# A recommendation tower on one core: relay of the interaction matrix by DMA, the dense part early, the last block in halves, and two per-piece operations done bank by bank

## The chip, the cores and the metric

One core of a Trainium2 chip runs the whole kernel. The metric is the device time in microseconds (us) of one execution. Three executions of the kernel before gave 201.75 us in the median (201.68 to 206.88).

## The reference

512 samples; each has 26 ids and a row of 256 dense features. Cut to what matters:

```
e   = rows of 26 tables at ids                       # (512, 26, 64)
x   = LN(r_dense_t @ Wd.T)                           # (512, 128)
y   = LN(e @ Ws.T)                                   # (512, 26, 128)
y   = LN(mix of the 26 features into 32 by Wsi)      # (512, 32, 128), norm over the 32
T   = [x ; y]                                        # 33 rows of 128
Z   = T @ T.T, lower triangle -> 528 numbers
z   = LN(Z @ Wl.T), first 384 columns
h   = relu([z, r_dense_t] @ W_top1 + b_top1)         # 512 wide
h   = relu(h @ W_top2 + b_top2)                      # 256 wide
out = h @ W_top3                                     # (512, 1)
```

LN is a layer norm with scale and offset. All is float32.

## The kernel before, in words

**Tiling.** The 512 samples are four blocks of 128 and sixteen pieces of 32 (`NPIECE`; `PPB` = 4 pieces a block). GpSimd gathers the table rows with 104 indirect DMAs (L238), 6 or 7 for a piece, back to back and waiting for nothing. Each engine's instruction order is written out by hand, as one loop over i; at a given i the engines work on piece i in the front half and on piece i-1 in the back half.

**One loop on TensorE, in order:** `weigh(i)` (L266, the norm's sums of squares by a Gram matrix, into pV), `embed(i-1)` (L291, into the two banks of pY), then whatever upper work falls in this loop, `mix(i)` (L281, into pU), `turn(i+1)` (L256, transposes), more upper work, `interact(i-1)` (L307, Z into pZ). Each engine runs strictly in this order, so an instruction that waits holds all that is behind it.

**Between them.** VectorE: `row_variance` (prod L655, rvar L662), `fold(i-2)` (L690, raises the semaphore z_fold), `rows_scaled` (L669), `variance(i-1)` (tvar L676), `scaled(i-1)` (trs L680, T L682). ScalarE: `low_columns(i-2)` (L525), `row_deviation` (L496), `squares(i-1)` (t L514), `deviation` (L518), `sums` (L502), `turned(i+1)` (L491), `biased(i)` (L507, writes the bias into both banks of pY for the next embed; it waits for `scaled(i-1)`).

**Upper work of a block of 128 samples** runs while later pieces go through. When the four pieces of block k are folded into zf, at loop 4(k+1)+1, TensorE's `relay(k)` (L318, L323) moves the Z entries from four 32-partition strips into 128 partitions by 48 matmuls with slices of the identity, the copies go to z9 (ScalarE, L530) and zr (VectorE `relaid`, L698), and `linear(k, 0)` and in the next loop `linear(k, 1)` multiply by Wl (L335, L336). Then `squares_summed` (L345, 4 products with ones), `upper_deviation` (L540), `upper_norm` (urs L703, zn L705), `first_layer` (L353, 3 chunks of z and 2 chunks of the dense input, 20 products), `second_layer` (L361) and `answer` (L368), a loop or so apart. The last block's upper work has no pieces beside it.

**Set-up** of weights runs inside loops 0 to 4: `dense_turned` and `dense_sums` in 0, `weight_rows` and `shift_rows` in 2, `single_rows` in 3, `offsets_folded` in 4.

**SyncE's queue** loads the inputs (L219), then wl, w1 (five DMAs, L225) and w2 as `r_done` counts 1, 2 and 3 pieces turned, and at the end stores the output (L229). Nothing else goes through it.

Of the kernel before, what the change touches and what calls it, by code (L numbers as in the profile page):

```python
# [11 lines left out]
P = 128  # L12
# [10 lines left out]
NK = 5  # L23
# [38 lines left out]
def build(nc, tables, index, consts, hi, small, ws_t, wsi_rows, dense_t, wd_t, wl, wlx, w1, w2, out):  # L62
# [3 lines left out]
    with ExitStack() as ctx:  # L66
# [21 lines left out]
        w1_sb = sb("w1_sb", [P, NK, H1])  # L88
# [54 lines left out]
        T = sb("T", [P, B, NCOL])  # L143
        zf = sb("zf", [P, 2, BG, FC])


        zr = sb("zr", [P, QC, P])
        z9 = sb("z9", [P, B])
        usq = sb("usq", [P, UO // P, P])
        usd = sb("usd", [P, P])  # L150
        urs = sb("urs", [P, P])
        zn = sb("zn", [P, USED // P, P])
        b1p = sb("b1p", [P, H1 // P])
        h1 = sb("h1", [P, H1 // P, P])
        h2 = sb("h2", [P, H2 // P, P])
# [23 lines left out]
        m_done, m_sb, n_done, n_sb = map(sem, ["m_done", "m_sb", "n_done", "n_sb"])  # L179
        l_done, l_sq, q_done, l_std, l_inv, l_sb = map(sem, ["l_done", "l_sq", "q_done", "l_std", "l_inv", "l_sb"])  # L180
        h1_done, h1_sb, h2_done, h2_sb, o_done, o_sb, out_done = map(
            sem, ["h1_done", "h1_sb", "h2_done", "h2_sb", "o_done", "o_sb", "out_done"])
# [6 lines left out]
        def first_upper(k):  # L189
            return PPB * (k + 1) + 1  # L190

        LOOPS = first_upper(NBLK - 1) + 4
        TURN_X, SHIFT, SINGLE, FOLD = 0, 2, 3, 4

# [19 lines left out]
        def _(sp):  # L214
            for dst, src, done in [(idx_in[:], index, ld_index), (ws_sb[:], ws_t, ld_ws), (const[:], consts, ld_const),
                                   (wsi_sb[:], wsi_rows, ld_wsi), (cols[:], small, ld_cols),
                                   (dense_sb[:], dense_t, ld_dense), (wd_sb[:], wd_t, ld_wd), (hi_sb[:], hi, ld_hi),
                                   (wlx_sb[:], wlx, ld_wlx)]:
                sp.dma_start(dst, src).then_inc(done, 16)  # L219
            sp.wait_ge(r_done, 1)  # L220
            sp.dma_start(wl_sb[:], wl).then_inc(ld_wl, 16)
            sp.wait_ge(r_done, 2)
            for c in range((USED + DENSE) // P):
                first = P * c if P * c < USED else P * c + UO - USED
                sp.dma_start(w1_sb[:, c, :], w1[first:first + P, :]).then_inc(ld_w1, 16)  # L225
# [18 lines left out]
        def _(pe):  # L244
# [50 lines left out]
            def interact(i):  # L295

                pe.wait_ge(t_scaled, i + 1)
                if i >= 1:
                    pe.wait_ge(z_fold, i)
                if i >= PPB and i % PPB == 0:  # L300
                    pe.wait_ge(n_sb, i // PPB)
                if i >= PPB + 1 and i % PPB == 1:
                    pe.wait_ge(l_std, i // PPB)
                for g in range(NG):
                    for s in range(4):
                        t = PS * i + 4 * g + s
# [4 lines left out]
            def relay(k):  # L311

                pe.wait_ge(z_fold, PPB * (k + 1))
                if k >= 1:
                    pe.wait_ge(o_sb, k)
                for s in range(4):
                    for r in range(2):
                        got = mm(pZ[PJ * r:PJ * (r + 1), SIDE + BG * s:SIDE + BG * (s + 1)],  # L318
                                 ident[:, PJ * s:PJ * (s + 1)], zf[:, k % 2, :, r], start=True, stop=True)
                got.then_inc(n_done, 1)  # L320
                for s in range(4):
                    for r in range(4):
                        got = mm(pM[PJ * r:PJ * (r + 1), P * s:P * (s + 1)], ident[:, PJ * s:PJ * (s + 1)],  # L323
                                 zf[:, k % 2, :, SC + QC * r:SC + QC * (r + 1)].rearrange("p g c -> p c g"),
# [3 lines left out]
            def linear(k, part):  # L328
# [4 lines left out]
                for m in range(2 * part, 2 * part + 2):  # L333
                    for c in range(QC):
                        mm(pM[:, P * m:P * (m + 1)], wg[:, c, P * m:P * (m + 1)], zr[:, c, :], start=c == 0, stop=False)  # L335
                    got = mm(pM[:, P * m:P * (m + 1)], w9c[:, P * m:P * (m + 1)], z9[:, samples(k)],  # L336
                             start=False, stop=True)
                got.then_inc(l_done, 1)

            def squares_summed(k):  # L340

                pe.wait_ge(l_sq, k + 1)
                pe.wait_ge(z_fold, min(NPIECE, PPB * (k + 1) + 1))
                for m in range(UO // P):
                    got = mm(pZ[:, SIDE:SIDE + P], ones[:], usq[:, m, :], start=m == 0, stop=m == UO // P - 1)  # L345
                got.then_inc(q_done, 1)

            def first_layer(k):
                pe.wait_ge(l_sb, k + 1)
                for m in range(H1 // P):  # L350
                    for c in range(NK):
                        rhs = zn[:, c, :] if c < USED // P else dense_sb[:, c - USED // P, samples(k)]
                        got = mm(pM[:, P * m:P * (m + 1)], w1_sb[:, c, P * m:P * (m + 1)], rhs,  # L353
                                 start=c == 0, stop=c == NK - 1)
                got.then_inc(h1_done, 1)

            def second_layer(k):
                pe.wait_ge(h1_sb, k + 1)
                for m in range(H2 // P):
                    for c in range(H1 // P):  # L360
                        got = mm(pM[:, P * m:P * (m + 1)], w2_sb[:, c, P * m:P * (m + 1)], h1[:, c, :],  # L361
                                 start=c == 0, stop=c == H1 // P - 1)
                got.then_inc(h2_done, 1)

            def answer(k):
                pe.wait_ge(h2_sb, k + 1)
                for c in range(H2 // P):
                    got = mm(pM[0:1, 256:256 + P], view["w3"][:, c:c + 1], h2[:, c, :],  # L368
                             start=c == 0, stop=c == H2 // P - 1)
                got.then_inc(o_done, 1)  # L370

# [19 lines left out]
            def shift_rows():  # L391
# [3 lines left out]
                pe.wait_ge(xsum_sb, 1)  # L395
# [10 lines left out]
            def offsets_folded():  # L406

                pe.wait_ge(w9_ready, 1)
                pe.wait_ge(ld_w1, 16 * NK)
# [8 lines left out]
            nc.tensor.transpose(pV[:, 0:P], wsc[:], ident).then_inc(wscT_done, 1)  # L418
            pe.wait_ge(fills_ready, 1)
# [5 lines left out]
            pe.wait_ge(wscT_sb, 1)  # L425
            mm(pV[:, 0:P], wscT[:], wscT[:], start=True, stop=True).then_inc(gram_done, 1)
# [3 lines left out]
            for i in range(LOOPS):  # L430
# [6 lines left out]
                if i == TURN_X:  # L437
                    dense_turned()
                if i == SHIFT:
                    shift_rows()  # L440
                if i == SINGLE:
                    single_rows()
                if i == FOLD:
                    offsets_folded()
                for k in range(NBLK):
                    if i == first_upper(k):
                        if k == 0:
                            pe.wait_ge(b1_ready, 1)
                        relay(k)
                    if i == first_upper(k) + 1:  # L450
                        linear(k, 1)
                    if i == first_upper(k) + 2:
                        if k == 0:
                            pe.wait_ge(w1_ready, 1)
                        first_layer(k)
                    if i == first_upper(k) + 3:
                        if k == 0:
                            pe.wait_ge(ld_w2, 16)
                        second_layer(k)
# [6 lines left out]
                if i == TURN_X:  # L466
                    dense_sums()
                for k in range(NBLK):
                    if i == first_upper(k):
                        if k == 0:  # L470
                            pe.wait_ge(wg_ready, QC)
                        linear(k, 0)
                    if i == first_upper(k) + 1:
                        squares_summed(k)
                    if i == first_upper(k) + 3:
                        answer(k)
                if 0 <= i - 1 < NPIECE:
                    if i == 1:
                        pe.wait_ge(xcol_sb, 1)
                    interact(i - 1)  # L480

        @block.scalar
        def _(act):
# [36 lines left out]
            def low_columns(i):  # L520
                act.wait_ge(z_done, i + 1)
                k, g = i // PPB, NG * (i % PPB)
                if k >= 2 and i % PPB == 0:
                    act.wait_ge(m_done, k - 1)
                a.copy(zf[:, k % 2, g:g + NG, :],  # L525
                       pZ[:, 0:SIDE].rearrange("p (g n) -> p g n", n=NCOL)[:, :, 0:FC]).then_inc(z_low, 1)

            def single_columns(k):
                act.wait_ge(n_done, k + 1)
                a.copy(z9[0:64, samples(k)], pZ[0:64, SIDE:SIDE + P]).then_inc(n_sb, 1)  # L530
# [360 lines left out]
```

## Time and profile before

| | |
|---|---|
| median of three executions | 201.75 us |
| the profiled execution's own time | 203.01 us |
| its span, first to last instruction | 201.2 us |
| mean granted TensorE clock | 0.924 of full speed |
| busy: TensorE 79%, its weight loads 61% | VectorE 55%, ScalarE 40%, GpSimd 50% |
| gather DMAs issued | 3.3 us to 133.9 us |

A window row gives the length of a stretch, then for each engine its busy time and in brackets the number of instructions, the granted clock (1.00 is 2.4 GHz), the mean share of the DMA engines, and GB/s. A timeline row begins with start and length in us. SPq is SyncE's queue; its rows are the time that issuing a DMA takes the engine, not the transfer.

### The profile page before, as it was taken

The numbers are of one execution on the slowest core, as the hardware profiler recorded it, in microseconds if no ns is written. First come the engines' busy times: TensorE is split into PE (matmuls) and PEld (weight loads), VectorE is DVE, ScalarE is ACT, GpSimd is POOL, SyncE is SP. The second block draws the span as 40 slices with busy tenths as digits, with TensorE's granted clock in tenths as the row PEclk, the third lists the DMA queues.
The fourth block names the chain that finished last, engine by engine and source line by source line (L and its number), as shares of the span: only waits on it lengthen the run. The fifth ranks groups of instructions, "written<-read, shape, count | busy, mean of one in ns | idle before, by whom it ended". The sixth has DMA issues, their size and how long they took to land.

```text
span 201.2 us, 5323 instructions
## 1 busy us (share of the span) xinstructions
PE 158.6 (79%) x2297; PEld 123.4 (61%) x2297; DVE 110.5 (55%) x222; ACT 81.4 (40%) x173; POOL 100.3 (50%) x108
## 2 busy tenths in 40 slices
PE   0690596695399599889988997998899798769474
PEld 0280454443178388778857884977688677459473
DVE  3359705884988673775658286628647681520300
ACT  2020243538253842734564363266444535310121
POOL 3778777777777777777777777760000000000000
PEclk9997558999669999999999997899999969969999
DMA  5516128411111111111111111110000000000000
GB/s 143 158 26 232 27 52 267 130 30 28 26 29 27 31 29 27 27 31 21 31 27 30 30 30 29 27 29 0 3 3 0 5 3 0 0 3 3 0 0 0
DMA packets 5945, 8.02 MB, mean 40 GB/s; under 512 B 2177, under 2 KB 3329, under 8 KB 5794
## 3 DMA queue, kind: packets, MB, share of 16 engines
q0 software_dynamic: 3328, 3.41, 8.8%
q1 hardware_dynamic: 2594, 4.27, 6.4%
q8 instruction: 18, 0.29, 0.7%
q14 instruction: 5, 0.04, 0.1%
HBM read 7.67 MB, written 0.00 MB: 38 GB/s over the span
## 4 chain that ended last, share of the span: by engine, by line
PE 55%; DVE 25%; ACT 12%; issue 5%; DMA 2%; SPq 1%
PE pM L353 10%; PE pM L335 8%; PE pV L266 7%; DVE T L682 6%; PE pU L281 5%; PE pZ L307 5%; PE pY L291 5%; PE pM L323 4%; DVE tvar L676 4%; ACT t L514 3%; DVE rvar L662 2%; PE pR L256 2%; DVE prod L655 2%; ACT pY L507 2%; PE pY L422 2%
## 5 line engine op out<-in xcount | busy, mean ns | idle before, releaser
L238 POOL DMA_INDIRECT rows<-in_tables,idx x104 | 100.1, 962 | 34.3 <-issue 31.4
L655 DVE TENSOR_TENSOR prod<-pV,rows 128x192 f32<-128x192 f32 (+1 forms) x32 | 10.5, 369 | 32.7 <-PE pV L266 32.7
L281 PE MATMUL pU<-wexp,rows 128*64 128x192 f32 (+4 forms) x256 | 22.2, 320 | 5.5 <-DVE rows L669 5.5
L281 PEld LDWEIGHTS pU<-wexp,rows 128*64 128x64 f32 x256 | 18.7, 147 | 11.3 <-DVE rows L669 5.8
L266 PE MATMUL pV<-gram,rowsT 64*128 64x64 f32 x208 | 17.4, 298 | 5.6 <-ACT rowsT L491 5.6
L676 DVE TENSOR_REDUCE tvar<-t 128x32 f32<-128x1024 f32 x16 | 19.5, 1220 | 3.9 <-ACT t L514 2.9
L291 PE MATMUL pY<-uT,wsg 64*128 64x512 f32 x64 | 20.1, 680 | 1.0 <-ACT pY L507 1.0
L307 PE MATMUL pZ<-T 128*32 128x34 f32 x1024 | 13.5, 200 | 9.1 <-DVE T L682 4.7
L507 ACT COPY pY<-bias 128x1024 f32<-128x1024 f32 x16 | 16.3, 1019 | 10.5 <-DVE bias L780 7.2
L266 PEld LDWEIGHTS pV<-gram,rowsT 64*128 64x128 f32 x208 | 15.2, 204 | 8.1 <-issue 7.5
L682 DVE TENSOR_TENSOR T<-pY,trs 128x1024 f32<-128x1024 f32 x16 | 19.6, 1224 | 0.6
L307 PEld LDWEIGHTS pZ<-T 128*32 128x32 f32 x1024 | 11.5, 110 | 12.8 <-issue 7.4
L335 PE MATMUL pM<-zr,wg 128*128 128x128 f32 x128 | 17.3, 278 | 0.8 <-DVE zr L698 0.8
L335 PEld LDWEIGHTS pM<-zr,wg 128*128 128x128 f32 x128 | 15.6, 192 | 3.6 <-issue 2.3
L496 ACT ACTIVATE rsd<-rvar,eps 128x7 f32<-128x7 f32 (+1 forms) x16 | 4.8, 300 | 30.8 <-DVE rvar L662 30.8
L514 ACT ACTIVATE t<-pY 128x1024 f32<-128x1024 f32 x16 | 16.1, 1009 | 1.5 <-PE pY L291 1.4
L353 PEld LDWEIGHTS pM<-zn,w_sb 128*128 128x128 f32 x96 | 13.1, 207 | 6.0 <-issue 3.8
L353 PE MATMUL pM<-zn,w_sb 128*128 128x128 f32 x96 | 14.9, 296 | 2.0 <-DVE zn L705 2.0
L502 ACT COPY uT<-pU 128x512 f32<-128x512 f32 x16 | 9.3, 584 | 10.1 <-PE pU L281 10.0
L518 ACT ACTIVATE tsd<-tvar,eps 128x32 f32<-128x32 f32 x16 | 5.1, 321 | 16.1 <-DVE tvar L676 16.1
L256 PE MATMUL pR<-const,rows 128*128 128x128 f32 (+1 forms) x56 | 10.4, 306 | 0.0
L353 PE MATMUL pM<-dense_sb,w_sb 128*128 128x128 f32 x64 | 10.0, 279 | 0.0
(104 smaller groups left out, 209.0 us busy)
## 6 DMA issues: line engine op xcount, KB each, us to landing
rows<-in_tables,idx POOLq DMA_INDIRECT x104, 2.4
w_sb<-in_w SPq DMA_DIRECT2D x5, 256.0 KB
wl_sb<-in_wl SPq DMA_DIRECT2D x1, 1024.0 KB, 4.9
dense_sb<-in_dense_t SPq DMA_DIRECT2D x1, 512.0 KB, 5.4
w_sb<-in_w SPq DMA_DIRECT2D x1, 512.0 KB, 4.0
const<-in_consts SPq DMA_DIRECT2D x1, 247.0 KB, 3.2
wsi_sb<-in_wsi_rows SPq DMA_DIRECT2D x1, 208.0 KB, 3.3
wd_sb<-in_wd_t SPq DMA_DIRECT2D x1, 128.0 KB, 5.3
```

The costliest lines, as they stand in the source:

```text
L238: pool.indirect_dma_start(out=rows[:, g, :], out_offset=None, in_=tables, in_offset=bass.IndirectOffsetOnAxis(ap=idx[:, g:g + 1], axis=0), ...
L266: got = mm(pV[:, 512 * h + D * j:512 * h + D * (j + 1)], rowsT[D * h:D * (h + 1), i % 2, P * j:P * (j + 1)], gram[D * h:D * (h + 1), :], s ...
L281: got = mm(pU[D * h:D * (h + 1), PJ * a:PJ * (a + w)], rows[:, chunk(i, c), :], wexp[:, c, k:k + w, :], start=n == 0, stop=n == len(both[0 ...
L291: got = mm(pY[:, 512 * h:512 * (h + 1)], wsg[D * h:D * (h + 1), :], uT[D * h:D * (h + 1), :], start=False, stop=True, skip_group_check=True)
L307: got = mm(pZ[PJ * s:PJ * (s + 1), NCOL * g:NCOL * (g + 1)], T[:, t, SC:], T[:, t, :], start=True, stop=True)
L335: mm(pM[:, P * m:P * (m + 1)], wg[:, c, P * m:P * (m + 1)], zr[:, c, :], start=c == 0, stop=False)
L353: got = mm(pM[:, P * m:P * (m + 1)], w1_sb[:, c, P * m:P * (m + 1)], rhs, start=c == 0, stop=c == NK - 1)
L507: a.copy(pY[:].rearrange("p (h n) -> p h n", h=2), bias[:].unsqueeze(1).to_broadcast([P, 2, SB * PJ])).then_inc(y_bias, 1)
L514: a.activation(t2[:].rearrange("p s q -> p (s q)"), pY[:], ACT.Square).then_inc(t_sq, 1)
L655: got = v.tensor_tensor(prod[:, h:m:2, :], pV[:, 512 * h:512 * h + D * n].rearrange("p (c d) -> p c d", d=D), rows[:, c:c + 2 * n - 1:2, : ...
L676: v.tensor_reduce(out=tvar[:], in_=t2[:], op=ALU.add, axis=AX.X).then_inc(t_var, 1)
L682: v.tensor_tensor(T[:, PS * i:PS * (i + 1), SC:], pY[:].rearrange("p (s q) -> p s q", q=PJ), trs[:].unsqueeze(2).to_broadcast([P, PS, PJ]) ...
```

## The change

1. **The first three blocks are relayed by DMA.** `relay` and its two copies go for blocks 0 to 2 (`NRELAY` = 3). In their place SyncE, once z_fold shows a block complete, issues 24 DMAs SBUF to SBUF on its one queue: 8 into z9 (32 partitions x 128 bytes) and 16 into zr (32 partitions x 512 bytes). `linear(b, 0)` on TensorE waits for all 24 (`relayed[b]`), and sits between `embed` and `mix` of loop p+3, where p is the last piece of the block; `linear(b, 1)` follows in the same loop, before `interact`. zf is laid out columns first, so that each DMA reads whole runs.
2. **The last block becomes two batches of 64 samples** (pieces 12-13 and 14-15). They keep the relay by matmul, in pR and pU instead of pM. Batch 3 is relayed in loop 15; the rest of both runs in loop 16 and after the loops, interleaved by hand.
3. **The dense half of the first layer is computed early:** `dense_layer(k)`, 8 products and 4 activations for each block, in loops 2, 2, 5 and 5, kept in hd. `first_layer` has 12 products instead of 20, VectorE adds hd (`dense_added`), and one relu over 4 x width replaces four.
4. **The squares of the upper norm** are added over their four parts on VectorE (`squares_added`), so that TensorE has one product with ones instead of four.
5. **Bank by bank:** `scaled` writes T in two halves (16 samples each, one bank of pY each), `interact` waits for a half at a time, and `biased` is two copies, each waiting for its half.
6. **Set-up order:** w1 is loaded at the start, ahead of wl; `offsets_folded` goes from loop 4 to 1, `weight_rows` and `shift_rows` from 2 to 3, `single_rows` from 3 to 4, `dense_sums` from 0 to 1; the Gram matrix comes before the bias sums; T holds two blocks instead of four.

The core of the diff:

```diff
+BATCHES = [(0, 4), (4, 4), (8, 4), (12, 2), (14, 2)]
+NRELAY = 3
@@ SyncE
+            for c in range(NU + ND):
+                first = P * c if P * c < USED else P * c + UO - USED
+                sp.dma_start(w1_sb[:, c, :], w1[first:first + P, :]).then_inc(ld_w1, 16)
             sp.wait_ge(r_done, 1)
             sp.dma_start(wl_sb[:], wl).then_inc(ld_wl, 16)
...
-            sp.wait_ge(o_sb, NBLK)
+            for b in range(NRELAY):
+                sp.wait_ge(z_fold, sum(BATCHES[b]))
+                if b >= 2:
+                    sp.wait_ge(l_done, 2 * (b - 1))
+                for s in range(4):
+                    for q in range(2):
+                        sp.dma_start(z9[PJ * q:PJ * (q + 1), P * b + BG * s:P * b + BG * (s + 1)],
+                                     zf[PJ * s:PJ * (s + 1), b % 2, q, :]).then_inc(relayed[b], 16)
+                    for q in range(4):
+                        sp.dma_start(zr[PJ * q:PJ * (q + 1), b % 2, P * s:P * (s + 1)],
+                                     zf[PJ * s:PJ * (s + 1), b % 2, SC + QC * q:SC + QC * (q + 1), :]
+                                     ).then_inc(relayed[b], 16)
+            sp.wait_ge(o_sb, len(BATCHES))
@@ TensorE
             def linear(b, part):
                 if part == 0:
-                    pe.wait_ge(m_sb, k + 1)
-                    pe.wait_ge(n_sb, k + 1)
+                    if b < NRELAY:
+                        pe.wait_ge(relayed[b], 16 * 24)
...
+            def squares_summed(b):
+                pe.wait_ge(l_sum, b + 1)
+                w = width(b)
+                mm(bank(b)[:, 3 * w:4 * w], ones[:], uss[:, b % 2, 0:w], start=True, stop=True).then_inc(q_done, 1)
...
+            def dense_layer(k):
...
+                for m in range(H1 // P):
+                    for c in range(ND):
+                        got = mm(pM[:, P * m:P * (m + 1)], w1_sb[:, NU + c, P * m:P * (m + 1)],
+                                 dense_sb[:, c, samples(k)], start=c == 0, stop=c == ND - 1)
+                got.then_inc(hd_done, 1)
...
+                if i == 2:
+                    dense_layer(0)
+                if i == 3:
                     shift_rows()
...
+                    if i == loop_of(b, "linear") and b < LAST:
+                        linear(b, 0)
+                    if i == loop_of(b, "sums") and b < NRELAY:
+                        squares_summed(b)
+                    if i == loop_of(b, "relay") and NRELAY <= b < LAST:
+                        relay(b)
                 if i < NPIECE:
                     mix(i)
                 if i + 1 < NPIECE:
                     turn(i + 1)
...
+                    if i == loop_of(b, "linear") and b < LAST:
+                        linear(b, 1)
...
+            squares_summed(LAST - 1)
+            relay(LAST)
+            first_layer(LAST - 1)
+            linear(LAST, 0)
+            linear(LAST, 1)
+            second_layer(LAST - 1)
+            squares_summed(LAST)
+            answer(LAST - 1)
+            first_layer(LAST)
+            second_layer(LAST)
+            answer(LAST)
@@ ScalarE
             def biased(i):
-                if i >= 1:
-                    act.wait_ge(t_scaled, i)
-                a.copy(pY[:].rearrange("p (h n) -> p h n", h=2),
-                       bias[:].unsqueeze(1).to_broadcast([P, 2, SB * PJ])).then_inc(y_bias, 1)
+                for h in range(2):
+                    if i >= 1:
+                        act.wait_ge(t_scaled, 2 * i - 1 + h)
+                    got = a.copy(pY[:, 512 * h:512 * (h + 1)], bias[:])
+                got.then_inc(y_bias, 1)
@@ VectorE
+                for h in range(2):
+                    t = PS * (i % (2 * PPB)) + SB * h
+                    v.tensor_tensor(T[:, t:t + SB, SC:], pY[:, 512 * h:512 * (h + 1)].rearrange("p (s q) -> p s q", q=PJ),
+                                    trs[:, SB * h:SB * (h + 1)].unsqueeze(2).to_broadcast([P, SB, PJ]),
+                                    ALU.mult).then_inc(t_scaled, 1)
...
```

## Rows read from the trace of the kernel before

**Rows 1.** The page's parts 1 and 2: busy time; the granted clock in 40 slices.

```profile
PE 158.6 (79%) x2297; PEld 123.4 (61%) x2297; DVE 110.5 (55%) x222; ACT 81.4 (40%) x173; POOL 100.3 (50%) x108
PEclk9997558999669999999999997899999969969999
```

**Rows 2.** Windows: stretch, length, busy time (instructions) of each engine, clock, DMA.

```profile
0.00:77.60 77.60, 53.00 (x672) 36.27 (x672) 48.60 (x116) 30.47 (x61) 56.79 (x63) 0.87 0.29 81
77.60:87.00 9.40, 7.93 (x139) 6.67 (x131) 6.16 (x11) 4.62 (x9) 7.27 (x8) 1.00 0.15 29
87.00:103.85 16.85, 16.07 (x267) 13.11 (x263) 10.61 (x19) 8.93 (x20) 12.62 (x14) 1.00 0.15 27
103.85:123.00 19.15, 17.06 (x299) 14.14 (x299) 11.77 (x21) 9.05 (x19) 14.54 (x16) 1.00 0.15 28
123.00:141.30 18.30, 17.57 (x263) 13.95 (x263) 10.53 (x19) 9.03 (x20) 9.05 (x10) 0.91 0.11 22
141.30:160.00 18.70, 16.61 (x298) 13.85 (x297) 11.47 (x20) 9.00 (x19) 0.00 (x0) 1.00 0.01 2
160.00:201.20 41.20, 30.33 (x390) 25.41 (x380) 11.31 (x19) 10.30 (x27) 0.00 (x0) 0.92 0.01 2
```

**Rows 3.** The timeline of loop 8, which runs from 96.05 to 103.78.

```profile
97.18 0.69 DVE L655 TENSOR_TENSOR prod<-pV,rows 128x256 f32<-128x256 f32 x2 [3.56 <-PE pV L266]
97.91 0.62 DVE L662 TENSOR_REDUCE rvar<-prod 128x7 f32<-128x448 f32 x1
98.44 0.31 DVE L690 COPY_PREDICATED zf<-hi_sb,pZ 128x128 f32<-128x128 int32 x1
98.77 1.00 ACT L514 ACTIVATE t<-pY 128x1024 f32<-128x1024 f32 x1
99.13 0.62 DVE L669 TENSOR_TENSOR rows<-rows,rrs 128x448 f32<-128x448 f32 x1
99.80 1.22 DVE L676 TENSOR_REDUCE tvar<-t 128x32 f32<-128x1024 f32 x1
99.97 1.25 PE L281 MATMUL pU<-wexp,rows 128*64 128x160 f32 x16
101.41 0.35 DVE L680 RECIPROCAL trs<-tsd 128x32 f32<-128x32 f32 x1 [0.39 <-ACT tsd L518]
101.80 1.23 DVE L682 TENSOR_TENSOR T<-pY,trs 128x1024 f32<-128x1024 f32 x1
103.08 0.77 PE L307 MATMUL pZ<-T 128*32 128x34 f32 x64 [0.54 <-DVE T L682]
```

**Rows 4.** The timeline of SyncE's queue.

```profile
0.74 0.39 SPq L219 DMA_DIRECT2D idx_in<-in_index  x1
4.50 0.43 SPq L219 DMA_DIRECT2D wlx_sb<-in_wlx  x1
28.54 2.23 SPq L225 DMA_DIRECT2D w_sb<-in_w  x5
199.65 0.32 SPq L229 DMA_DIRECT2D out_y<-ysb  x1
```

**Rows 5.** DMA issues: tile, size of each, median us from issue to landing.

```profile
idx_in<-in_index SPq DMA_DIRECT2D x1, 104.0 KB, 2.0
```

**Rows 6.** Waits of SyncE's queue: total us, times, longest us.

```profile
SPq L66 <- DMA out_y<-ysb: 0.8, 1, 0.8
```

**Rows 7.** The timeline of weight loads: L412's products have 1 moving column, L335's 128.

```profile
60.97 2.75 PEld L412 LDWEIGHTS pM<-cols,w_sb 128*128 128x128 f32 x24 [0.81 <-DVE w9c L756]
75.56 0.97 PEld L335 LDWEIGHTS pM<-zr,wg 128*128 128x128 f32 x8
```

**Rows 8.** Groups by line: count, busy us, mean ns, idle before.

```profile
L703 DVE RECIPROCAL urs<-usd 128x128 f32<-128x128 f32 x4 | 3.8, 953 | 11.2 <-ACT usd L540 11.2
```

**Rows 9.** The timeline of the set-up on VectorE.

```profile
14.90 3.57 DVE L786 TENSOR_TENSOR wexp<-wsic,const 128x192 f32<-128x192 f32 x13
52.34 0.62 DVE L655 TENSOR_TENSOR prod<-pV,rows 128x192 f32<-128x192 f32 x2
```

More of the change, by code:

```diff
@@ L338, in linear @@
+                    got = mm(to, w9c[:, P * m:P * (m + 1)], of_batch(b, z9), start=False, stop=True)
                 got.then_inc(l_done, 1)
[L340 to L349, printed above, removed]
+            def squares_summed(b):
+                pe.wait_ge(l_sum, b + 1)
+                w = width(b)
+                mm(bank(b)[:, 3 * w:4 * w], ones[:], uss[:, b % 2, 0:w], start=True, stop=True).then_inc(q_done, 1)
@@ L350, in first_layer @@
+            def first_layer(b):
+                pe.wait_ge(l_sb, b + 1)
+                w = width(b)
                 for m in range(H1 // P):
[L351 to L354, printed above, removed]
+                    for c in range(NU):
+                        got = mm(bank(b)[:, w * m:w * (m + 1)], w1_sb[:, c, P * m:P * (m + 1)],
+                                 zn[:, b % 2, w * c:w * (c + 1)], start=c == 0, stop=c == NU - 1)
@@ L429, in _ @@
             pe.wait_ge(gram_ready, 1)
[L430 removed]
+            for i in range(NPIECE + 1):
                 if i < NPIECE:
@@ L436, in _ @@
                     embed(i - 1)
[L437 to L439 removed]
+                if i == 1:
+                    dense_sums()
+                if i == 2:
+                    dense_layer(0)
+                if i == 3:
                     shift_rows()
[L441 removed]
+                if i == 4:
                     single_rows()
[L443 to L457, printed above, removed]
[L458 to L459 removed]
+                if i == 5:
+                    pe.wait_ge(w9_ready, 1)
+                    dense_layer(2)
+                for b in range(len(BATCHES)):
+                    if i == loop_of(b, "second") and b < NRELAY:
+                        if b == 0:
+                            pe.wait_ge(ld_w2, 16)
+                        if i == NPIECE:
+                            interact(i - 2)
+                        second_layer(b)
+                    if i == loop_of(b, "linear") and b < LAST:
+                        if b == 0:
+                            pe.wait_ge(hd_sb, NBLK)
+                            pe.wait_ge(wg_ready, QC)
+                        linear(b, 0)
[3 more added lines that the diff above has]
+                        relay(b)
                 if i < NPIECE:
@@ L465, in _ @@
                     turn(i + 1)
[L466 to L479, printed above, removed]
-                    interact(i - 1)
+                if i == 0:
+                    dense_turned()
+                if i == 1:
+                    offsets_folded()
+                if i == 2:
+                    dense_layer(1)
+                if i == 5:
+                    dense_layer(3)
+                for b in range(len(BATCHES)):
+                    if i == loop_of(b, "first") and b < NRELAY:
+                        if b == 0:
+                            pe.wait_ge(w1_ready, 1)
+                        first_layer(b)
+                    if i == loop_of(b, "answer") and b < NRELAY:
+                        answer(b)
+                    if i == loop_of(b, "linear") and b < LAST:
+                        linear(b, 1)
+                if 0 <= i - 1 < NPIECE and i != NPIECE - 1:
+                    if (i - 1) % PPB == 0:
+                        pe.wait_ge(xcol_sb, (i - 1) // PPB + 1)
+                    interact(i - 1)
+            squares_summed(LAST - 1)
[9 more added lines that the diff above has]
+            answer(LAST)
         @block.scalar
@@ new lines, in first_relu, with second_relu @@
+            def first_relu(b):
+                act.wait_ge(h1_add, b + 1)
+                w = width(b)
+                a.activation(h1[:, b % 2, 0:4 * w], h1[:, b % 2, 0:4 * w], ACT.Relu).then_inc(h1_sb, 1)
+            def second_relu(b):
+                act.wait_ge(h2_done, b + 1)
+                w = width(b)
+                for m in range(H2 // P):
+                    got = a.activation(h2[:, b % 2, w * m:w * (m + 1)], bank(b)[:, w * m:w * (m + 1)], ACT.Relu,
+                                       bias=view["b2"][:, m:m + 1])
+                got.then_inc(h2_sb, 1)
@@ new lines, in relaid, with squares_added @@
+            def relaid(b):
+                dve.wait_ge(m_done, b - NRELAY + 1)
+                w = QC * width(b)
+                v.tensor_copy(zr[:, b % 2, 0:w], bank(b)[:, 0:w]).then_inc(m_sb, 1)
+            def squares_added(b):
+                dve.wait_ge(l_sq, b + 1)
+                w = width(b)
+                v.tensor_reduce(out=uss[:, b % 2, 0:w], in_=usq[:, b % 2, 0:4 * w].rearrange("p (m n) -> p n m", n=w),
+                                op=ALU.add, axis=AX.X).then_inc(l_sum, 1)
```

363 lines of the change are left out of this document (219 added, 144 removed).

## The prediction

> **What bounds the kernel now.** I read the page's busy shares first [rows 1]. TensorE has the most, 79%, but its weight loads fill only 61% and no engine is full. So the order of the work bounds, not one engine.
>
> The windows by loop come next [rows 2]. In the rows up to 141.3 GpSimd's count falls to 0: the gathers end 60 us before the end. From loop 6 on (77.6) the pieces come later than their rows do. A group of four loops takes 16.85 + 19.15 = 36.0 us, so 9.0 a piece, with one light loop of 7.8. The gathers of four pieces need about 26 x 1.25 = 32.5 us (104 of them in 130.6 us, the table of times). The last stretch, 160.0 to 201.2, has 41.2 us for the last piece and the last block's upper work.
>
> The timeline of light loop 8 gives the chain of one piece [rows 3]: `weigh` from 96.05, prod 97.18, rvar, t 98.77, tvar 99.80, trs 101.41, T 101.80 to 103.03, `interact` 103.08 to 103.78. All engines take part, and every us added to one of them before T is a us of the loop. TensorE's upper work (`linear`, `first_layer`) comes on top where it doesn't fit beside VectorE.
>
> **The change, part by part.**
>
> *Relay by DMA.* SyncE may start when z_fold shows the block's last piece, folded in the loop before `linear`. The fold ends at 98.75 in loop 8, 2.7 after the loop's start; in the odd loops (6 chunks) it is about 0.3 less: 2.4 [rows 3]. Then 24 DMAs go out one after the other. Nine in a row started 0.74 to 4.50, a pitch of 3.76/8 = 0.47; five in a row took 2.23, 0.45 each; the 32-partition one, wlx, cost as much (0.43) as the 128-partition ones, so size doesn't help [rows 4]. I take 23 x 0.47 = 10.8 to the start of the last one and 2.0 to its landing [rows 5]: 12.8 us. A lone DMA was issued in 0.32 [rows 4] and the output landed 0.8 after its issue ended [rows 6], so the low end is 24 x 0.32 + 0.8 = 8.5; the high end is 13.5, with the landing at the 2.4 us of a gather plus some queueing.
>
> `linear(b,0)` wants to start 2.0 after the start of its loop (after `weigh` and `embed`). The loop between is light. With T in two halves (below) it takes about 7.25 where it is odd. The data come 2.4 + 0.1 + 12.8 - 7.25 = 8.05 after the loop's start: **TensorE waits 6.0 us, three times**, with `mix`, `turn`, `linear(b,1)` and `interact` queued behind it, and through `mix` the sums and the next embed. Nothing is late enough to cover it: VectorE and ScalarE finish T of the piece before meanwhile. After the landing come linear 2.2, mix 1.2, turn 0.6, linear 2.2, interact 0.8 = 7.0, all TensorE [rows 3, 7]. From the start of the light loop to the end of the linear loop: 2.4 + 0.1 + 12.8 + 7.0 = 22.3, against 19.15 and 18.7 for the same two loops before [rows 2]. The relay's matmuls and copies that this removes are already out of the 22.3.
>
> The Trainium skill, "DMA: Bandwidth & Descriptors", section "Issuing engines are not separate DMA queues", says that the sequencer's time to start a DMA is usually small beside the DMA itself; by it the relay would end some 2 us after the fold and cost nothing. The trace says otherwise for many small ones in a row.
>
> *Clock.* The granted clock fell to half in several short spells [rows 1]. Loops 11 and 12 had one and took 18.30, loops 7 and 8 none and took 16.85: 1.45 a spell [rows 2]. Each 6 us wait of TensorE probably brings one, partly inside the wait: 1.0 each taken, 0 and 1.5 the ends.
>
> *Loops 7, 11, 15 (norm and first layer).* `first_layer` falls from 20 products to 12: two weight loads each at 0.12 [rows 7], from 4.7 to 2.8. `squares_summed` falls by 0.7. But VectorE gets `squares_added` (512 elements, 0.7 by rvar's 448 in 0.62), ahead of `rows_scaled`, and `upper_norm` (0.95 + 0.56) ahead of tvar [rows 3, 8]. Its chain: 2.1 + fold 0.3 + 0.7 + rows 0.8 + norm 1.5 + tvar 1.25 + 0.7 + T 1.4, then half an interact: 9.4. With loop 8, 7.6, that is 17.0 (before: 16.85, and 18.3 with its spell) [rows 2].
>
> *Bank by bank.* A copy half as long is 0.69 and not 0.61, so two cost 1.4 for 1.23; but the last `interact` needs half of its 0.77, and the first half is done beside: 0.25 less in a light loop. The bias copy is no longer late in any loop, but it was waited for little.
>
> *Dense part.* Four times 16 weight loads at 0.115 = 1.8 on TensorE and 1.2 to 1.5 on ScalarE, in loops 2 and 5. It lies partly in the path, as does `offsets_folded` (2.75) in loop 1, where VectorE now waits for it ahead of tvar [rows 7].
>
> *Set-up.* `weigh(0)` comes 5 us sooner, but `mix(0)` still waits for wexp, ready at 18.5 [rows 9], perhaps 1 sooner. The five w1 loads beside the first gathers may delay those by 1.3, half of which shows. Walked engine by engine with the rows' durations, loops 1 to 6 start at 25.4, 39.5, 47.8, 56.7, 69.3, 78.6 (mix(0) after wexp; the wait for the fold; two dense layers; 3.6 of `shift_rows`; the weight rows, last one at 62.9 where prod stood at 52.34 a loop earlier; `single_rows` and two dense layers). Loop 6 started at 77.6 [rows 2]: **+1.0**, and 3 either way.
>
> *Last block in halves.* A product with 1 column came every 0.115, with 128 every 0.12 [rows 7]: the weight load sets the pace, so products of 64 columns cost as much as of 128. The last block thus pays 2 x (4.4 linear + 2.8 + 1.9) on TensorE. Batch 3's first part hides beside piece 15. What is left after piece 15's interact, 19.2 after the start of loop 15: relay 2.6, first_layer(3) 2.7, linear(4) 4.4, second_layer(3) 1.8, norm 1.6, first_layer(4) 2.8, add and relu 0.8, second 1.9, the rest 3.3 = 21.9. So 41.1 from loop 15 to the end, for 41.2 [rows 2]: **nothing**, 3 either way.
>
> **The sum**, after minus before:
> - to loop 6: +1.0
> - loop 6: the fold of loop 5 at 73.3, data at 86.1, and 7.0: ends at 93.1, so 14.5 for 9.4: +5.1
> - loops 7, 8: +0.15; loops 9, 10: 22.3 - 19.15 = +3.15; loops 11, 12: 17.0 - 18.3 = -1.3; loops 13, 14: 22.3 - 18.7 = +3.6
> - the rest: 0; three clock spells: +3.0
>
> Together +14.7. The profiled execution took 203.0 with a span of 201.2, so it would take 217.7; on the median 201.75, lower by 1.3, it is 216.4. Hand-walked loops leave out chances for the stalls to be taken up by slack at both their ends; I take 1.4 off for that and say **215.0**. Its own range: 206 to 221.
>
> **Rivals.**
>
> *The relay hides (faster).* If an issue SBUF to SBUF costs so little that the 24 land within 6.8 us of the fold, the three waits and spells go: 6.0 + 6.0 + 5.5 + 3.0 = 20.5 off 215.0 + 1.4, so 196, 3% faster: a group is then 33.3 for 36.0. For it: the relay's matmuls do leave TensorE, which has the largest share. Against: no issue in the trace was under 0.32, and 24 of those are 7.7 by themselves [rows 4]. The skill's rule above is this rival. Chance 0.17.
>
> *The issue at its low end (same).* 8.5 instead of 12.8 takes 4.3 off each of the three waits, 12.9, and most of the clock spells, 2: 201 to 202; with one of the two ends only, up to 206. A series of lone issues is what it needs, and the series in the trace have 0.45 or more. Chance 0.15.
>
> *A slower start or clock (slower still).* A full 1.5 for each wait's spell (+1.5) and 3 more in the set-up, whose waits are longer than before: 216.4 + 4.5 = 221, and 219 to 223. Chance 0.10.
>
> The forecast itself has 0.58.
>
> **Numbers.** A measurement of this kernel tells about 2% (4 us) from no change. Slower 0.58 + 0.10 = 0.68; same 0.15; faster 0.17. The range 200 to 221 takes in the low end of the issue cost and most of the slower case; it leaves out the hidden relay (0.17) and the top. The likeliest case alone has 206 to 221.
>
> **What would show it.** Right: SyncE's queue with 24 issues at a pitch of 0.45 to 0.47 in three runs of 11 us; waits of L335's successor on DMA of 5 to 6 us, three times; loops 6, 10 and 14 of about 15 us; loops 9 and 13 of 7.3; PEclk low around them; loop 6 at 78.6; products of width 64 at 0.11 to 0.12; the last 41 us as long as before. Wrong: a pitch under 0.3, or loop 6 starting much sooner than 75, or 64-wide products at 0.06, which would take some 5 us off the last stretch.

## The result and the profile after

The changed kernel took 242.0 us in the median of ten executions (239.1 to 251.3); before, ten gave 202.2. The ratio is 1.194, 95% interval 1.188 to 1.200: 19% slower. The prediction had the direction, slower, and said 215 with a range of 200 to 221: the size is far out. Executions of one kernel differ here by up to 5%, the longer ones at a lower mean clock, so a ratio or a range without the word median leaves the longer ones out (239 to 242 for the change). The profile is of an execution of 250.4 us (span 248.6); its long tail is set beside those of e3, e8 and e10 below.

The windows of the changed kernel at the three loops that hold `linear`, and from the last `weigh` to the end:

```profile
82.44:103.53 21.09, 10.92 (x147) 9.77 (x142) 5.20 (x10) 5.51 (x14) 16.07 (x17) 0.76 0.19 39
127.73:148.34 20.61, 10.55 (x142) 9.37 (x141) 5.20 (x10) 4.84 (x11) 5.67 (x6) 0.75 0.13 23
173.75:195.63 21.88, 11.00 (x150) 9.82 (x141) 5.20 (x10) 4.52 (x10) 0.00 (x0) 0.69 0.06 12
195.63:248.60 52.97, 45.27 (x486) 41.13 (x478) 15.73 (x30) 11.01 (x31) 0.00 (x0) 0.71 0.01 1
```

Each of the three loops takes 21 us, of which TensorE is busy half. Before, the whole group of loops 7 and 8 took 16.85 [rows 2]. The forecast for such a loop was 14.5 to 15. The clock column, 0.69 to 0.76, says that part of the work that is left runs at the lower level (1.2 GHz).

The longest waits for a DMA, from the view of waits:

```profile
PE pM L384 <- DMA zr<-zf: 31.1, 3, 10.9
```

31.1 us in three waits, where three of 6.0 were forecast. SyncE's queue in the timeline at the first of them:

```profile
77.20 1.23 SPq L258 DMA_DIRECT2D z<-zf  x2
78.47 3.37 SPq L261 DMA_DIRECT2D zr<-zf  x4
81.88 1.23 SPq L258 DMA_DIRECT2D z<-zf  x2
83.15 2.49 SPq L261 DMA_DIRECT2D zr<-zf  x4
...
90.76 2.51 SPq L261 DMA_DIRECT2D zr<-zf  x4
```

and the same instructions seen by line (min/median/max of the issue, ns; and the time to landing):

```profile
L261 SPq DMA_DIRECT2D zr<-zf x48: 584/591/1642, 78.5 to 184.8; - x48
...
DMA to landing us min/median/max: 1.8/1.8/2.9
```

The 24 issues run from 77.20 to 93.27: 16.1 us. The pitch is 0.63, not 0.47 [rows 4], and in each of the three series one issue takes longer, up to 1.64. The landing takes 1.8, where 2.0 was forecast.

The light loops took 7.2 and 7.5, for a forecast of 7.25 and 7.6. The page's busy shares, and its row of the granted clock:

```profile
PE 179.1 (72%) x2263; PEld 145.3 (58%) x2263; DVE 115.1 (46%) x248; ACT 85.9 (35%) x197; POOL 100.5 (40%) x108
...
PEclk9986955699659965999996598899756999955555
```

TensorE has 34 products fewer than before and is busy 20 us longer [rows 1]; 12 of these lie in the last stretch (45.27, against 33.32 for the same products in e10 below).

### The profile page after: what moved, and what is told of

Read it like the earlier page. It is cut to its first block, busy times and chain, and to the rows that moved or that the text cites. A ratio compares the mean times of both kernels' runs of the same rounds, so it can differ in the third digit from the quotient of the medians.

```text
span 248.6 us, 5370 instructions
## 1 busy us (share of the span) xinstructions
PE 179.1 (72%) x2263; PEld 145.3 (58%) x2263; DVE 115.1 (46%) x248; ACT 85.9 (35%) x197; POOL 100.5 (40%) x108
## 4 chain that ended last, share of the span: by engine, by line
PE 43%; SPq 17%; DVE 15%; POOL 7%; issue 6%; ACT 5%; DMA 4%
SPq L261 12%; POOL rows L274 7%; PE pM L384 7%; SPq L258 6%; PE pU L317 3%; PE pV L302 3%; PE pU L384 3%; PE pM L399 3%; PE pZ L342 3%; DVE tvar L796 2%; PE pM L428 2%; PE pU L399 2%; DMA zr<-zf 2%; DVE T L804 2%; DVE rvar L782 2%
## 5 line engine op out<-in xcount | busy, mean ns | idle before, releaser
L274 POOL DMA_INDIRECT rows<-in_tables,idx x104 | 100.2, 964 | 34.4 <-issue 31.4
L384 PE MATMUL pM<-zr,wg 128*128 128x128 f32 x96 | 17.9, 347 | 31.1 <-DMA zr<-zf 31.1
L384 PEld LDWEIGHTS pM<-zr,wg 128*128 128x128 f32 x96 | 16.3, 257 | 33.6 <-DMA zr<-zf 22.6
L317 PEld LDWEIGHTS pU<-wexp,rows 128*64 128x64 f32 x256 | 18.9, 148 | 16.7 <-DVE rows L789 11.1
L589 ACT COPY pY<-bias 128x512 f32<-128x512 f32 x32 | 18.4, 598 | 7.8 <-DVE bias L919 6.1
L804 DVE TENSOR_TENSOR T<-pY,trs 128x512 f32<-128x512 f32 x32 | 20.6, 686 | 0.6
L342 PEld LDWEIGHTS pZ<-T 128*32 128x32 f32 x1024 | 11.7, 115 | 9.1 <-issue 7.6
L596 ACT ACTIVATE t<-pY 128x1024 f32<-128x1024 f32 x16 | 16.1, 1008 | 1.1 <-PE pY L327 1.0
L292 PE MATMUL pR<-const,rows 128*128 128x128 f32 (+1 forms) x56 | 11.3, 320 | 1.8 <-DMA rows<-in_tables,idx 1.8
L428 PEld LDWEIGHTS pM<-dense_sb,w_sb 128*128 128x128 f32 x64 | 9.1, 226 | 2.3 <-issue 1.5
L825 DVE TENSOR_REDUCE uss<-usq 128x128 f32<-128x512 f32 (+1 forms) x5 | 4.3, 852 | 12.4 <-ACT usq L618 12.4
L399 PE MATMUL pM<-zn,w_sb 128*128 128x128 f32 x72 | 9.6, 296 | 0.1
```

The costliest lines, as they stand in the source:

```text
L274: pool.indirect_dma_start(out=rows[:, g, :], out_offset=None, in_=tables, in_offset=bass.IndirectOffsetOnAxis(ap=idx[:, g:g + 1], axis=0), ...
L317: got = mm(pU[D * h:D * (h + 1), PJ * a:PJ * (a + w)], rows[:, chunk(i, c), :], wexp[:, c, k:k + w, :], start=n == 0, stop=n == len(both[0 ...
L384: mm(to, wg[:, c, P * m:P * (m + 1)], z[:, c], start=c == 0, stop=False)
L399: got = mm(bank(b)[:, w * m:w * (m + 1)], w1_sb[:, c, P * m:P * (m + 1)], zn[:, b % 2, w * c:w * (c + 1)], start=c == 0, stop=c == NU - 1)
L589: got = a.copy(pY[:, 512 * h:512 * (h + 1)], bias[:])
L596: a.activation(t2[:].rearrange("p s q -> p (s q)"), pY[:], ACT.Square).then_inc(t_sq, 1)
```

## The experiments

The kernel before ran beside each of them on the same chip: 200.6 to 204.4. e1 to e4 ran on one chip, e5 to e8 on a second, e9 to e11 on a third and e12 on a fourth.

### e1: the change once more

No edit. 

> The changed kernel as it is, for a second profile and as the measure beside the other three. Theory: 240 to 242 us; SyncE issues its 24 relay DMAs at a pitch of 0.62 us or more, the three loops with linear take 20 to 22 us each, and TensorE's clock is at its lower level through most of the last 30 us. Rival: those are traits of one disturbed profile, and an undisturbed one shows loops of 15 us and a fast clock at the end.

Measured: 237 to 240, median 239.9. The waits and the pitch came again (linear loops of 19.7, 20.7 and 21.8), so the rival fell for the loops. For the tail it is half right: the profiled execution had the low clock for the last 32 us again, but took 248.0; those of 237 to 240 can't have had all of it.

### e2 and e10: the relay back on TensorE

```diff
-                        pe.wait_ge(relayed[b], 16 * 24)
+                    pe.wait_ge(m_sb, b + 1)
+                    pe.wait_ge(n_sb, b + 1)
...
-                    if i == loop_of(b, "relay") and NRELAY <= b < LAST:
+                    if i == loop_of(b, "relay") and 1 <= b < LAST:
                         relay(b)
```

with block 0's relay at the end of loop 5, and the relay DMAs of all three blocks left out. 

> The changed kernel with only the relay of blocks 0 to 2 put back on TensorE (48 products a block, one copy on ScalarE and one on VectorE, as in the kernel before; block 0's at the end of loop 5, the others in loops 9 and 13). Theory (the wait for 24 DMAs is most of the loss): the three linear loops fall from 21 to 9 us, the three loops before them grow by 2 to 2.5: 36 - 7 = 29 less, so 211 to 214. Rival (the wait only took the place of a later one, or the clock falls anyway): over 228.

Measured: median 206.4 (201.1 at the least), beside 237 to 240 for e1 and 202.4 to 202.9 for the kernel before. Without the relay DMAs the loss is gone, some 36 us; the theory had 29 from the loops alone, and clock that comes back in the tail too can be the rest, which isn't shown by itself. e10 is the same kernel again, with more executions: 

> The matmul relay with the last block in halves once more, with more rounds, beside e9 on the same chip. Theory (halves cost by themselves, with no DMA relay about): 4 to 8 us over the same kernel with the block whole (e5, about 200), so 204 to 208, with the slow clock in the last 12 us or more. Rival (halves cost only where the DMA waits have slowed the clock before): within 1.5 us of e5.

Measured: 204.2 median (201.9 to 207.5), ratio 1.011 to before (1.001 to 1.022). Its windows at two linear loops and over the tail:

```profile
82.14:91.16 9.02, 9.02 (x145) 7.91 (x141) 5.90 (x11) 4.48 (x9) 6.89 (x8) 1.00 0.15 29
...
149.93:158.90 8.97, 8.97 (x151) 7.86 (x142) 5.20 (x10) 4.55 (x10) 0.00 (x0) 1.00 0.02 4
158.90:200.10 41.20, 33.32 (x486) 29.42 (x478) 15.73 (x30) 10.99 (x31) 0.00 (x0) 0.97 0.01 2
```

Without the wait a linear loop is 9.0 with TensorE full, and the tail with the halves is 41.2. Its clock was low in the last 3 us alone, where the theory had 12 or more. Eight of the products 64 columns wide in that tail:

```profile
183.20 1.06 PE L373 MATMUL pU<-zr,wg 128*128 128x64 f32 x8
```

At the full clock they take as long as eight of 128 columns (1.06, in the rows of e3 below).

### e3: the last block whole

```diff
-BATCHES = [(0, 4), (4, 4), (8, 4), (12, 2), (14, 2)]
+BATCHES = [(0, 4), (4, 4), (8, 4), (12, 4)]
```

and the hand-written end for one batch in place of two. 

> The changed kernel with only the last block put back in one piece of 128 samples; the relay DMAs of blocks 0 to 2 stay. Theory (products 64 columns wide take the time of 128-column ones, and TensorE's clock falls under them for the last 32 us): the stretch from the last weigh to the end falls from 53 to about 41, so 228 to 232, with the clock up for most of it. Rival (the clock falls in the tail whatever the width, because TensorE waits there for the other engines): at most 4 less, 236 to 240.

Measured: 233.5 to 236.0, median 234.7, against 237 to 240: about 4 us by the halves, nearer to the rival than to the theory. The linear loops (the second and third window with the light loop ahead of them) and the tail:

```profile
80.11:100.21 20.10, 11.33 (x149) 9.94 (x142) 5.20 (x10) 4.87 (x11) 15.43 (x16) 0.75 0.20 38
118.78:147.43 28.65, 15.97 (x249) 13.28 (x241) 10.19 (x20) 8.95 (x20) 12.81 (x14) 0.76 0.14 28
164.36:192.85 28.49, 14.99 (x251) 12.41 (x241) 10.19 (x20) 8.59 (x19) 0.00 (x0) 0.82 0.06 12
192.85:232.10 39.25, 26.93 (x352) 22.45 (x344) 15.21 (x25) 9.55 (x24) 0.00 (x0) 0.91 0.01 1
```

39.25 at a clock of 0.91 for the whole block, 41.2 at 0.97 for the halves in e10. Its chain of waits through the first linear loop shows how the wait is built up and what comes behind it:

```profile
88.72 0.59 SPq L261
89.32 0.04 issue
89.36 1.81 DMA zr<-zf
91.17 0.14 issue
91.30 2.05 PE pM L382 x8
```

From the fold on (74.2) the chain is nothing but issues on SyncE's queue, 0.59 and 0.04 by turns with one of 1.15. What comes behind it, in the timeline of TensorE and in windows over the wait and the work:

```profile
91.30 2.05 PE L382 MATMUL pM<-zr,wg 128*128 128x128 f32 x8 [8.65 <-DMA zr<-zf]
97.18 1.06 PE L382 MATMUL pM<-zr,wg 128*128 128x128 f32 x8
```

```profile
82.00:84.00 2.00, 0.65 (x4) 0.00 (x0) 0.93 (x3) 0.28 (x1) 1.39 (x3) 1.00 0.21 44
88.00:90.00 2.00, 0.00 (x0) 0.00 (x0) 0.94 (x2) 0.00 (x0) 1.70 (x2) 0.50 0.26 52
93.30:95.30 2.00, 2.00 (x12) 2.00 (x11) 0.00 (x0) 0.00 (x0) 1.55 (x2) 0.50 0.18 33
95.30:97.30 2.00, 2.00 (x24) 1.81 (x24) 0.00 (x0) 0.38 (x1) 1.53 (x2) 1.00 0.19 33
```

The first eight products of `linear` take 2.05 us, eight of the same form six us later take 1.06: the clock fell to its lower level while TensorE waited, and was still there for the first 4 us of its work. The three waits of this run were 8.7, 10.0 and 10.9 us.

### e4: linear one loop later

```diff
+            if b < 2:
+                return p + {"relay": 2, "linear": 4, "sums": 5, "first": 5, "second": 6, "answer": 6}[stage]
```

> The changed kernel with linear, norm, first and second layer of blocks 0 and 1 one loop later, so that one more loop (7.5 us) lies between the relay DMAs and their use; block 2 stays. Theory (a latency that needs covering): the wait of 10 to 12 us falls to 3 or 4 for two blocks, 14 to 18 less with the clock spells: 222 to 227. Rival (the DMAs themselves slow the engines or the gathers beside them, or the waits are made up for elsewhere): 236 to 241.

Measured: 228.7 and 231.4 (median of all 233.3): 9 us less than e1, where 14 to 18 were expected. The profile is of an execution of 236.9. Its view of waits:

```profile
PE pM L386 <- DMA zr<-zf: 15.0, 3, 11.1
```

and the windows of the linear loop of block 0 and the next one:

```profile
88.17:100.70 12.53, 12.08 (x145) 10.07 (x141) 4.99 (x10) 4.99 (x10) 9.48 (x11) 0.71 0.18 35
100.70:111.91 11.21, 9.28 (x135) 7.94 (x128) 8.14 (x14) 4.22 (x11) 8.47 (x10) 0.85 0.15 28
```

The waits did what the theory said: 15.0 in all, 11.1 of it block 2's, so under 4 for the other two. But the linear loop is 12.5 in this execution, not 9, at a clock of 0.71. Covering the latency gave back the wait, and not all of the clock.

### e8: sixteen DMAs

```diff
-                    for q in range(2):
-                        sp.dma_start(z9[PJ * q:PJ * (q + 1), P * b + BG * s:P * b + BG * (s + 1)],
-                                     zf[PJ * s:PJ * (s + 1), b % 2, q, :]).then_inc(relayed[b], 16)
```

> The changed kernel with the 8 DMAs into z9 of each of the first three blocks left out (those rows of z9 stay zero), so 16 instead of 24. Theory (the issue time in a row is the relay's length): 8 x 0.62 = 5 us less for each of three waits, and with shorter waits less of the slow clock: 222 to 226. Rival (landing or contention sets the length): at most 4 us less in all.

Measured: 223.1 to 226.4, median of all 225.9, 13 to 14 less than e1. The first block's issues in the timeline of SyncE's queue:

```profile
75.55 10.64 SPq L258 DMA_DIRECT2D zr<-zf  x16
```

and the linear loops in windows:

```profile
82.90:97.71 14.81, 11.99 (x142) 10.67 (x141) 5.20 (x10) 4.73 (x10) 11.16 (x12) 0.77 0.18 35
122.07:139.04 16.97, 11.51 (x151) 10.22 (x141) 5.20 (x10) 4.92 (x11) 10.30 (x11) 0.80 0.18 35
163.10:180.02 16.92, 11.41 (x151) 10.12 (x141) 5.20 (x10) 4.53 (x10) 0.00 (x0) 0.80 0.06 12
```

and its waits, and its tail, which has the halves as the changed kernel has:

```profile
PE pM L381 <- DMA zr<-zf: 13.7, 3, 5.5
180.02:224.60 44.58, 36.68 (x486) 32.68 (x478) 15.73 (x30) 11.01 (x31) 0.00 (x0) 0.87 0.01 2
```

Sixteen take 10.6 us, 0.66 each with the long one. A third of the DMAs less, and the three waits fall from 29 (e1) to 31 us to 13.7, the loops from 20 to 22 us to 15 to 17. The issue time in a row sets the relay's length; the rival falls.

### e7 and e11: the price of an issue by itself

Series of DMAs that nobody waits for, on SyncE's queue. 

> The kernel before, plus five series of 8 DMAs on SyncE's queue into a tile that nobody reads: SBUF to SBUF of 32 partitions x 128 bytes, of 32 x 512 bytes, of 128 x 512 bytes, then HBM to SBUF of 32 x 512 and of 128 x 512 bytes. Theory (an issue that reads SBUF costs more than one that reads HBM): pitch 0.62 for the first two, 0.45 to 0.47 for the last two; the third tells whether the source or the 32 partitions do it. Rival (the pitch of 0.62 belongs to the number of partitions): 0.62 also for the fourth, 0.46 for the third. The time stays that of the kernel before, within 1 us.

> The kernel of e5 plus four series of 4 DMAs of 128 partitions into tiles that nobody reads: HBM to SBUF with rows of 2 KB that lie end to end (the form of the w1 load), HBM to SBUF with 512-byte rows cut out of 2 KB rows, SBUF to SBUF with 2 KB a partition, SBUF to SBUF with 512 bytes a partition. Theory (the form of the source sets the issue time: end to end rows 0.45, cut rows 0.57, SBUF 0.62 or more): 0.45, 0.57, 0.62 to 0.75, 0.62 to 0.75. Rival (the issue is slower wherever pieces and gathers are in flight, whatever the form): all four within 0.05 of each other.

Measured, e7 by line and form (issue time, min/median/max in ns):

```profile
L244 SPq DMA_DIRECT2D pr<-const x24: 507/595/1446, 62.2 to 87.0; - x24
L244 SPq DMA_DIRECT2D pr<-in_wlx x8: 342/422/1373, 90.9 to 95.0; - x8
L244 SPq DMA_DIRECT2D pr<-in_w x8: 347/432/1289, 100.3 to 104.4; - x8
```

and e11's four series in the timeline:

```profile
89.03 1.76 SPq L266 DMA_DIRECT2D pw<-in_w  x4
97.59 1.75 SPq L266 DMA_DIRECT2D pn<-in_w  x4
108.92 2.50 SPq L266 DMA_DIRECT2D sw<-w_sb  x4
116.10 2.40 SPq L266 DMA_DIRECT2D sn<-w_sb  x4
```

From HBM an issue takes 0.42 to 0.43 in the median, with 32 or 128 partitions, whole rows or cut ones; from SBUF 0.59 to 0.60, with 32 or 128 partitions, short or long rows. The source decides, and neither number of partitions nor row length matters, as the theory of e7 said; the 0.57 that e11's theory expected for cut rows was wrong (four took 1.75, 0.44 each). All of them write to SBUF. In three of e7's five series of eight one issue took 1.3 to 1.45, in the other two none; what makes an issue long stays open. The probes cost the kernel nothing in e7 (201.4); e11 took 208.0 in its one execution, where e5 lies between 199 and 208, and isn't read for its time.

### e5, e6, e9, e12: what is left of the change

e5 is e2 and e3 together: relay on TensorE and block whole. 

> The changed kernel with the relay of all blocks on TensorE and the last block whole: of the change, the early dense part, the bank-by-bank work, the added squares and the new set-up order are left. Theory (relay DMAs and halves are the two losses, the rest is a small gain): the middle loops as in the run with the matmul relay (34.3 us for four, 36 to 37 before), the tail 39 us as in the run with the last block whole, so 196 to 199, 1.5 to 3% under the kernel before. Rival (the rest of the change costs too, in the set-up and by the added squares): 201 to 205.

Measured: 198.8 to 201.6, ratio 0.992 to before (0.987 to 0.997), so faster by 0.8%, where the theory had 1.5 to 3% and the rival no gain. The tail in its profile:

```profile
158.70:197.80 39.10, 27.11 (x352) 22.66 (x344) 15.21 (x25) 9.58 (x24) 0.00 (x0) 0.90 0.01 1
```

The four loops 11 to 14 took 34.5 and the tail 39.1, both as the theory had them. What it left out is the set-up: loop 6 starts at 82.0 here, and at 77.6 in the kernel before.

Beside e5, e10 (the same with the halves) took 201.9 to 203.4. The two ratios, 1.011 and 0.992, differ by 1.9% with intervals of 1% and 0.5% either way, and the two profiles by 2.3 us: so the halves cost 2 to 4 us without any relay by DMA, about the low end of e10's theory, and not within the 1.5 of its rival.

e6 is the kernel before with the bank-by-bank part alone:

```diff
+                for h in range(2):
+                    t = PS * i + SB * h
+                    v.tensor_tensor(T[:, t:t + SB, SC:], pY[:, 512 * h:512 * (h + 1)]...
```

> The kernel before with only T scaled and the bias copied bank by bank. Theory (the light loop falls from 7.74 to about 7.5, the others are set by TensorE): 0.25 less in the four or five loops that wait for T, so 200.5 to 201.5, no change that can be told. Rival (the two extra instructions a loop cost VectorE and ScalarE more than they save): 202.5 or more.

Measured: 199.4 in the median of four (198.8 to 200.1), ratio 0.985 (0.980 to 0.991). Better than both: the light loop fell from 7.74 to 7.49, as expected, and the loops with `linear(k,1)` from 9.2 and 9.4 to 8.7 to 9.0, which I hadn't counted. e5 holds this part too, and its ratio is no better (0.992 with an interval that touches e6's): the rest of the change gave nothing in the sum. Its profile beside e6's says where: loop 6 starts 4.6 us later (82.0 for 77.4), loops 6 to 14 take 1.9 less (76.7 for 78.6), and the tail 3.2 less (39.1 for 42.3).

e9 takes one wait out of e5's set-up. In loop 1 of the changed kernel's profile VectorE waited 9 us for TensorE's products with the offsets before it could start on tvar:

```diff
-                if i == 1:
-                    offsets_folded()
                 for b in range(NRELAY):
...
                 if i == 1:
+                    offsets_folded()
                     columns()
```

> The kernel of e5 (relay on TensorE, last block whole) with VectorE's offsets_folded of loop 1 moved from ahead of tvar to behind T, so that VectorE no longer sits idle until TensorE's 24 products with the offsets are done. Theory (the set-up's order costs 9 us of the head start, and this wait is the first part of it): loop 1 falls from 13.5 to about 11, 2 to 3 us less in all: 196 to 198. Rival (loop 1 is set by TensorE's own list: dense_sums, mix, turn, offsets, interact): under 1 us less.

Measured: median of all six 197.7 (192.8 at the least), beside 203.9 for the kernel before (200.6 at the least): some 3% faster. Loop 1 fell from 13.5 to 12.7 only, which is the rival's case (under 1 us). Where the rest of its gain over e5 (201.5 in the median, on another chip) comes from isn't shown.

e12 moves ScalarE's `weight_sums` one loop earlier. 

> The kernel of e9 with ScalarE's weight_sums at the end of loop 2 instead of loop 3, so that VectorE finds them done: in e9 VectorE waited 3.3 us for them. Theory: VectorE's prod of loop 4 comes 2 to 3 us sooner (60 instead of 62.3), of which the 2.5 us of ScalarE in loop 2 take up to 1 back: 195 to 196.5, 3% under the kernel before. Rival (ScalarE's sums push the next row_deviation and squares back by as much): within 0.5 us of e9.

Measured: median of all 197.3 (192.2 at the least) beside 206.5 (201.9 at the least). Loop 4 fell from 12.9 to 10.8, loops 1 and 2 grew by 1.3 and 0.6: the medians are within 0.5 of each other, the rival. Both e9 and e12 beat the two kernels of this study, by medians without an interval.

## Why the prediction was right or wrong

**The steps that held.** The bound of the kernel before and the chain of one piece were read rightly: light loops forecast at 7.25 and 7.6 took 7.15 to 7.22 and 7.49. TensorE waits three times for the relay with everything queued behind it, and nothing covers it: e2, e4 and e8 show that this is the cause. The first rival, a hidden relay, fell: the shortest issue in a relay was 0.51, where it needed under 0.3. The weight loads set the pace of the 64-column products as forecast (e10), and with the clock up the tail with halves took 41.2 (e10) for a forecast of 41.1. That it equals the tail of before is a sum of two things: the whole block took 39.1 in e5 for 41.2 before, and the halves cost 2 on top.

**A number that came out by luck.** The norm-and-first-layer loop took 9.5 for 9.4, where the clock stayed up. The terms given for it add up to 9.1, not 9.4, and they follow another path: VectorE through the upper norm and tvar to T. In the trace TensorE waits for the added squares, then for the rows behind them, and then its own `mix`, `turn` and `first_layer` end last, ahead of `interact`:

```profile
106.86 0.49 PE L392 MATMUL pM<-uss,ones 128*128 128x128 f32 x2 [1.53 <-DVE uss L825]
107.55 1.26 PE L317 MATMUL pU<-wexp,rows 128*64 128x96 f32 x16 [0.20 <-DVE rows L789]
109.48 2.92 PE L399 MATMUL pM<-zn,w_sb 128*128 128x128 f32 x24
```

The same loop without the added squares and with all 20 products of `first_layer` (e6) took 8.9.

**The step that failed: the relay's price.** I took 0.47 an issue from the loads at the start and put a high end of 13.5 us on the whole [rows 4, 5]. Measured: 0.63 an issue, one of about 1.3 in a series, 1.8 for the landing: the fold's end to the data took 17.1 (e3, 74.2 to 91.3) for 12.8, beyond the high end of 13.5. That is 4.3 a block, 13 in all. The series in the rows of before were all loads from HBM, at 0.42 to 0.43 an issue in e7 and e11 too; none was from SBUF to SBUF, which takes 0.59 there, and the range was drawn as if there had been one. What the bound lacked was room for a kind of DMA that the trace doesn't hold.

**The second: the clock.** I priced a spell at 1.0 each, from a spell of 3.4 us. Behind waits of 9 to 11 us there were spells of 10 to 14 us (e3), from within the wait to past the first products of `linear`, and after some of them another in the next loop. In e3, from the landing at 91.3 to the loop's end at 100.2 there were 8.9 us for work of 7.0, and the next loop took 11.05 for 9.4: 3.5 for this block; 2.3 and 1.4 for the others by the same count, 7.2 for 3.0 in the sum. In e4's profile block 0 kept it with hardly a wait. The tail, too, has a part at the lower level. 241 us of the change are some 239 of span, and in the profiles of e1 and e3 the last `weigh` starts at 193, so I estimate the tail at about 46, 5 more than in e10; e8's was measured at 44.6. Why it is longest in this kernel, and shorter in e10 with the same products, stays open.

**Smaller ones.** Loop 6 started at 80.1 (e3), 81.6 (e1) and 82.4 (the change's own profile) and not at 78.6: 1.5 to 3.8, for 3 given either way; loop 2 took 11.1 to 11.7 for 8.3, more than half of it at the lower level. `squares_added` took 1.02 for 0.7:

```profile
105.78 1.02 DVE L825 TENSOR_REDUCE uss<-usq 128x128 f32<-128x512 f32 x1
```

It reads its 512 elements in strides of 128, and rvar's row was one of neighbours; that this is the reason isn't shown. It lies in the chain of the loop, as the rows above say. The deduction of 1.4 for slack had no row behind it and went the wrong way. The bank-by-bank part was worth 3 us in the kernel before (e6, 1 to 2%), and I had given it 0.25 in light loops alone: those that end with an `interact` held by T gain too, by up to 0.6.

**The sum again:** 216.4 before the deduction, 13 for the issues, 4 for the clock behind the waits, 5 for the tail's, 2 for the set-up make 240; 242 was measured, and the last 2 have no name.

## What to carry to other kernels

Moving work off the busiest engine onto a queue helps only if the queue's serial time fits into the slack between producer and user: count the DMAs, multiply by the issue time of that very kind, and compare it with the loop that is to hide it. When an engine waits, price its clock after the wait as well as the wait. A split into narrower products gains nothing on TensorE where the weight load sets the pace, and copies done in two halves along the banks can gain where the next engine can start on the first (1 to 2% here). A change of several parts hides its gains: here the bank-by-bank part alone beat the whole.

## What the runs showed of the hardware

- Issuing a DMA into SBUF on SyncE's queue takes 0.59 to 0.60 us where the source is SBUF (32 and 128 partitions, 128 bytes to 2 KB a partition) and 0.42 to 0.43 where it is HBM (32 and 128 partitions, 512 bytes to 2 KB; e7, e11). The Trainium skill, "DMA: Bandwidth & Descriptors", section "Issuing engines are not separate DMA queues", calls this time usually small beside the DMA; here 24 of them were 15 to 16 us beside a landing of 1.8.
- Each series of 16 or 24 relay DMAs had one issue or two of 1.0 to 1.9 us (e4 had the longest), three of e7's five series of eight had one of 1.3 to 1.45, and the series of four in e11 had none.
- Around a wait of 8.7 us TensorE's granted clock went to 1.2 GHz within the wait and was there for 10 us in all, 4 of them behind the wait (e3); eight products of one form took 2.05 instead of 1.06.
- With 128x128 float32 weights, eight products took 1.06 us with 64 moving columns as with 128, at the full clock (e10, e3).
